# Graph attention group by group under its gather, with prefix scans along the edge rows

**Profile.** How to read it: one execution, slowest core, us unless ns; L and a number is a source line. 1 busy time by engine, 2 the same in 40 slices (tenths; PEclk the granted TensorE clock), 3 DMA queues, 4 the chain that set the end, 5 groups by cost and what they waited for, 6 DMA issues and landing times.

```text
span 2914.5 us, 33127 instructions
## 1 busy us (share of the span) xinstructions
PE 1182.6 (41%) x8854; PEld 1033.6 (35%) x8854; DVE 1241.9 (43%) x3829; ACT 295.9 (10%) x865; POOL 1728.7 (59%) x1975
## 2 busy tenths in 40 slices
PE   2445444352332323633333333364477733232333
PEld 2434444232322323333232332253376423232323
DVE  3222222251111111667767677686688721111114
ACT  1000000010000000322232220000000400000000
POOL 4777777527777776077777774502511057777772
PEclk9666666676665666866666665555599876566665
DMA  3212111121211121344444443203354821121121
GB/s 87 53 52 53 53 52 52 36 59 52 53 52 52 52 53 46 106 139 133 124 147 124 138 133 112 100 0 115 124 189 158 231 83 52 52 53 52 52 52 42
DMA packets 143789, 245.68 MB, mean 84 GB/s; under 512 B 32379, under 2 KB 101003, under 8 KB 137355
## 3 DMA queue, kind: packets, MB, share of 16 engines
q0 software_dynamic: 53248, 110.01, 14.7%
q1 hardware_dynamic: 87269, 133.62, 14.0%
q10 hardware_dynamic: 3238, 1.66, 0.2%
HBM read 191.49 MB, written 53.68 MB: 84 GB/s over the span
## 4 chain that ended last, share of the span: by engine, by line
POOL 52%; issue 22%; DVE 10%; PE 9%; DMA 4%; POOLq 1%; ACT 1%; DVEq 1%; SPq 1%; ACTq 0%
POOL ring L313 49%; PE psum L328 3%; DVE onehot L1472 3%; DVE hot L1422 3%; DMA ring<-table,idx_stage 1%; POOL pick_sum L1109 1%; PE psum L548 1%; DMA kept_rows<-ring 1%; POOL pick_sum L1111 1%; PE psum L1281 1%; PE psum L544 1%; POOL pick_sum L1108 1%; PE psum L542 1%; DVE xn L618 1%; POOL pick_sum L1112 1%
## 5 line engine op out<-in xcount | busy, mean ns | idle before, releaser
L313 POOL DMA_INDIRECT ring<-table,idx_stage x1248 | 1184.4, 949 | 620.1 <-issue 374.1
L389 DVE TENSOR_TENSOR acc<-acc,psum 128x256 f32 x75 | 31.6, 421 | 1162.7 <-PE psum L328 1162.7
L313 POOL DMA_INDIRECT ring<-in_x,idx_stage x416 | 398.0, 957 | 161.2 <-issue 125.3
L328 PE MATMUL psum<-onehot,ring 128*128 128x128 f32 x2550 | 465.2, 367 | 0.0
L328 PEld LDWEIGHTS psum<-onehot,ring 128*128 128x128 f32 x2550 | 450.9, 279 | 17.0 <-issue 17.0
L325 PE MATMUL psum<-zeros 1*128 1x256 bf16 x75 | 27.5, 366 | 956.9 <-DMA ring<-table,idx_stage 741.6
L325 PEld LDWEIGHTS psum<-zeros 1*128 1x128 bf16 x75 | 7.4, 99 | 967.9 <-issue 967.9
L1233 PE MATMUL psum<-onehot,ones 128*128 128x128 f32 x850 | 154.5, 366 | 135.6 <-ACT onehot L1186 135.6
L1233 PEld LDWEIGHTS psum<-onehot,ones 128*128 128x128 f32 x850 | 150.5, 279 | 137.2 <-issue 137.2
L349 DVE TENSOR_TENSOR onehot<-psum,key_stage 128x2176 f32<-128x2176 f32 x75 | 181.9, 2425 | 10.3
L1328 DVE SCALAR_TENSOR_TENSOR acc<-acc,kk_stage,psum 128x128 f32<-128x128 int16 x425 | 116.1, 343 | 108.9 <-PE psum L1233 108.6
(11 more groups left out here) (245 smaller groups left out, 1563.8 us busy)
## 6 DMA issues: line engine op xcount, KB each, us to landing
kept_rows<-ring SPq DMA_DIRECT2D x25, 1122.0 KB, 5.3
ring<-kept_rows SPq DMA_DIRECT2D x25, 1122.0 KB, 5.0
acc<-dst_rows SPq DMA_DIRECT2D x50, 544.0 KB, 3.7
ring<-table,idx_stage POOLq DMA_INDIRECT x1248
acc<-pair_rows SPq DMA_DIRECT2D x25, 544.0 KB, 6.2
table<-tb SPq DMA_DIRECT2D x25, 512.0 KB, 2.9
ring<-in_x,idx_stage POOLq DMA_INDIRECT x416
table<-tb SPq DMA_DIRECT2D x25, 264.0 KB, 3.4
```

The costliest lines, as they stand in the source:

```text
L313: pool.indirect_dma_start(ring[:, h, k, 0:ps.width], None, ps.table, bass.IndirectOffsetOnAxis(ap=idx_stage[:, h, k:k + 1], axis=0)).then_ ...
L328: mm = nc.tensor.matmul(bank[b][0:width, OFF[k]:OFF[k] + P], a_, b_, start=False, stop=(k == TB - 1), skip_group_check=True)
```

**Starting point.**

| what | value |
|---|---|
| median of 3 runs | 2916.43 us (2915.52 to 2916.74) |
| profiled execution: its time, its span | 2916.32 us, 2914.5 us |
| busy share PE, PEld, VectorE, ScalarE, GpSimd | 41%, 35%, 43%, 10%, 59% |
| chain that ended last | GpSimd 52%, issue 22%, VectorE 10%, PE 9%, DMA 4% |
| gather issues L313 on that chain | 49% of the span |

**Computes.**

```python
def _gat_relation(x, src, dst, rel_mask, W, b, a_src, a_dst, n):
    h = x @ W
    s_score = h @ a_src
    d_score = h @ a_dst
    e_logit = jax.nn.leaky_relu(s_score[src] + d_score[dst], SLOPE)
    e_logit = jnp.where(rel_mask, e_logit, -jnp.inf)
    sl_logit = jax.nn.leaky_relu(s_score + d_score, SLOPE)
    seg = jnp.concatenate([dst, jnp.arange(n, dtype=dst.dtype)])
    logits = jnp.concatenate([e_logit, sl_logit])
    m = jax.ops.segment_max(logits, seg, num_segments=n)
    p = jnp.exp(logits - m[seg])
    denom = jax.ops.segment_sum(p, seg, num_segments=n)
    feats = jnp.concatenate([h[src], h], axis=0)
    num = jax.ops.segment_sum(p[:, None] * feats, seg, num_segments=n)
    return num / denom[:, None] + b
...
x = _layernorm(x + _L2_gnn_ref(x, edge_index, edge_type_4, ...), axis=-1)
```

**Change tried.** The five sweeps of the attention layer become one. The ring has three slots; a group is worked on when the next one has been gathered, since an edge's segment may reach 64 edges into the neighbours. Logits are turned by PE into rows (17 tiles x 4 relations = 68 partitions, edges along the row), maxima and denominators of a segment are found by prefix scans forwards and backwards on VectorE, the shares are turned back, ScalarE scales the gathered rows in place, VectorE makes plain one-hots of all 17 tiles in one instruction, and PE sums rows and, in a second run of matmuls, shares per node. Rows are no longer stored and reloaded. GpSimd is left with the gather alone. A general path (`general(q)`) stands ahead of the loop for other inputs; with these inputs it goes once through one group. Some preparation moves ahead of the second layer. The functions `Pick`, `keep`, `max_block`, `den_block_`, `sum_block` and `sums_out` are gone.

```diff
-        ring = sb("ring", [P, 2, TB, GW])
+        ring = sb("ring", [P, 3, TB, GW])
...
-            def keep(n, h, m):
-                sp.wait_ge(A2.gathered[h], A2.gathered_by(h, m))
-                sp.dma_start(kept[bass.ds(n, 1), :, :].rearrange("o p c -> (o p) c"),
-                             ring[:, h, :, :].rearrange("p k g -> p (k g)")).then_inc(kept_in[h], 16)
...
-            def block(n, h, m, ahead):
...
-            def sums_out(n, h, m):
...
-            def max_block(n, h, m):
...
-            def den_block_(n, h, m):
...
-            def sum_block(n, h, m):
...
+            def group(q, n, h, use, tiles):
+                pool.wait_ge(staged3[h], q * SLOT_USES[h] + use + 1)
+                pool.sem_inc(pool_go, 1)
+                for k in tiles:
+                    pool.indirect_dma_start(
+                        ring[:, h, k, 0:GW], None, A2.table,
+                        bass.IndirectOffsetOnAxis(ap=idx_stage[:, h, k:k + 1], axis=0)).then_inc(gathered3[h], 16)
+            with pool.Fori(0, Q) as q:
+                group(q, 0, 0, 0, range(LEAD, TB))
+                groups(pool, lambda n, h, use, before, last: group(q, n, h, use, range(TB - TRAIL if last else TB)))
...
+            def rows_of(q, g, slot):
+                c = q * NB + g
+                act.wait_ge(same_set, c + 1 + START)
+                nc.scalar.activation(cut, same, ACT.Identity, bias=low_bias[0:RW, :], scale=-LOW).then_inc(masks_set, 1)
+                act.wait_ge(rows_less, c + 1)
+                nc.scalar.activation(p_row, p_row, ACT.Exp)
+                nc.scalar.activation(q_row, q_row, ACT.Exp).then_inc(rows_exped, 1)
+                act.wait_ge(c_chain, c * 4 + 3 + START)
+                for i, (lo_, hi_) in enumerate(CHUNKS):
+                    for k in range(lo_, hi_):
+                        last = nc.scalar.activation(ring[:, slot, k, 0:F], ring[:, slot, k, 0:F], ACT.Copy, scale=share_ahead[:, k:k + 1])
+                    last.then_inc(scaled, 1)
+                first = act.snap(c * T_)
+                with act.Fori(0, T_) as t:
+                    act.wait_ge(w_asums, first + t + 1)
+                    act.wait_ge(asum_turned, first + t + START)
+                    nc.scalar.copy(asum_row, bank[2][0:R2, 0:PAIR]).then_inc(asum_out, 1)
+                if isinstance(g, int) and g + 3 >= NB:
+                    return
+                act.wait_ge(w_sums, c * T_ + T_ + START)
+                act.wait_ge(s_kept, c + 1 + START)
+                stage_slot(g + 3, slot)
+            act.wait_ge(tails[1].normed, NBATCH + START)
+            act.wait_ge(A2.ready, NB * 16 + START)
+            with act.Fori(0, Q) as q:
+                act.wait_ge(w_sums, q * T_ * NB + START)
...
+                def body(n, h, use, before, last):
+                    keep_s(q, n, h, use)
+                    rows_of(q, n - 1, before)
+                groups(act, body)
...
+            def pick_mm(hot, used, first_node, taken_, steps, at):
+                for w in range(2):
+                    pe.wait_ge(hot[w], at + 1 + START)
+                    if w == 0:
+                        pe.wait_ge(taken_, at * steps + START)
+                        nc.tensor.matmul(bank[5][:, 0:TB * PW2], zeros16[:, 0:P], zeros16[:, 0:TB * PW2], start=True, stop=False, skip_group_check=True)
                     for k in range(TB):
...
+            def turn_in(q, g):
+                c = q * NB + g
+                pe.wait_ge(staged_rows, c + 1)
+                for i in range(3):
+                    nc.tensor.transpose(bank[0][0:RW, i * P:(i + 1) * P], z_stage[:, i * R2:i * R2 + RW], ident[:, :])
+                    nc.tensor.transpose(bank[1][0:RW, i * P:(i + 1) * P], top_stage[:, i * R2:i * R2 + RW], ident[:, :])
+                nc.tensor.transpose(bank[1][0:RW, 3 * P:4 * P], self_stage[:, R2:R2 + RW], ident[:, :]).then_inc(turned_rows, 1)
+            def turn_back(q, g):
+                pe.wait_ge(shares_set, q * NB + g + 1)
+                nc.tensor.transpose(bank[3][:, 0:RW], share_row, ident[0:RW, 0:RW]).then_inc(shares_back, 1)
+            def sums(q, g, h):
+                c = q * NB + g
+                first = pe.snap(c * T_)
+                with pe.Fori(0, T_) as t:
+                    at = first + t
+                    pe.wait_ge(acc_added, at + q + 1 + START)
+                    nc.tensor.matmul(bank[7][:, 0:PAIR], zeros16[:, 0:P], zeros16[:, 0:PAIR], start=True, stop=False, skip_group_check=True)
+                    for i, (lo_, hi_) in enumerate(CHUNKS):
+                        pe.wait_ge(scaled, c * len(CHUNKS) + (i + 1))
+                        if i == 0:
+                            pe.wait_ge(w_hot, at + 1)
+                        for k in range(lo_, hi_):
+                            mm = nc.tensor.matmul(bank[7][:, OFF[k]:OFF[k] + P], ring[:, h, k, 0:F], onehot[:, k, :], start=False, stop=(k == TB - 1), skip_group_check=True)
+                    mm.then_inc(w_sums, 1)
+                    pe.wait_ge(asum_out, at + START)
+                    nc.tensor.matmul(bank[2][:, 0:PAIR], zeros16[:, 0:P], zeros16[:, 0:PAIR], start=True, stop=False, skip_group_check=True)
+                    pe.wait_ge(c_chain, c * 4 + 4 + START)
+                    for k in range(TB):
+                        mm = nc.tensor.matmul(bank[2][0:R2, OFF[k]:OFF[k] + P], mask_f[:, k, :], onehot[:, k, :], start=False, stop=(k == TB - 1), skip_group_check=True)
+                    mm.then_inc(w_asums, 1)
+                    pe.wait_ge(asum_out, at + 1 + START)
+                    pe.wait_ge(asum_added, at + q + 1 + START)
+                    for w in range(2):
+                        tr = nc.tensor.matmul(bank[3][:, P + w * R2:P + (w + 1) * R2], asum_row[:, w * P:(w + 1) * P], ident[0:R2, 0:R2], start=True, stop=True)
+                    tr.then_inc(asum_turned, 1)
+            pe.wait_ge(targets_set, 1)
+            with pe.Fori(0, Q) as q:
+                pe.wait_ge(acc_added, q * (T_ * NB + 1) + START)
+                pe.wait_ge(asum_added, q * (T_ * NB + 1) + START)
+                nc.tensor.matmul(bank[7][:, 0:PAIR], zeros16[:, 0:P], zeros16[:, 0:PAIR], start=True, stop=True, skip_group_check=True)
+                nc.tensor.matmul(bank[3][:, P:P + 2 * R2], zeros16[:, 0:P], zeros16[:, 0:2 * R2], start=True, stop=True, skip_group_check=True).then_inc(banks_clear, 1)
+                general(q)
+                pick(q, 0)
+                pick(q, 1)
+                def body(n, h, use, before, last):
+                    turn_in(q, n - 1)
+                    if not last:
+                        pick(q, n + 1)
+                    turn_back(q, n - 1)
+                    sums(q, n - 1, before)
+                groups(pe, body)
...
+            def hot_rows(hot, used, at, loaded, loads, first_node):
+                dve.wait_ge(loaded, loads)
+                for w in range(2):
+                    dve.wait_ge(used[w], at + START)
+                    al.tensor_scalar(hotT[:, w, :], rows16, node_of[:, bass.ds(first_node + w, 1)], None, ALU.is_equal).then_inc(hot[w], 1)
...
+            def hot_pick(q, j):
+                hot_rows(pick_hot, pick_used, q * NB + j, rows_in, (q * NB + j + 1) * 16, j)
+            def take_pick(q, j):
+                at = q * NB + j
+                dve.wait_ge(pick_used[1], at + 1 + START)
+                masked_pick(j).then_inc(pick_out, 1)
+                dve.wait_ge(pick_out, at * 2 + 1 + START)
+                al.tensor_reduce(ds_edge[:, bass.ds(j * TB + 1, TB), :], picked_terms, AX, ALU.add).then_inc(pick_out, 1)
+            def logits(q, n, h, use):
+                dve.wait_ge(gathered3[h], slot_gathered_by(h, use, q))
+                dve.wait_ge(pick_out, (q * NB + n) * 2 + 2 + START)
+                zc = Chain(dve, z_chain, 2)
+                zc.begin(q * NB + n)
+                got = z_edge[:, bass.ds(n * TB + 1, TB)]
+                zc.link(al.tensor_tensor(got, ring[:, h, :, F], ds_edge[:, bass.ds(n * TB + 1, TB), 0], ALU.add))
+                zc.did(al.scalar_tensor_tensor(got, got, SLOPE, got, ALU.mult, ALU.max))
...
+            def stage_rows(q, g):
+                c = q * NB + g
+                dve.wait_ge(codes_in, (c + 1) * 16)
+                al.tensor_tensor(same, codes[:, 1:2 * P + 1], codes[:, 0:2 * P], ALU.is_equal).then_inc(same_set, 1)
+                low = rel_low[:, bass.ds(g * TB, TB + 2), :]
+                z3 = z_stage.rearrange("p (k r) -> p k r", r=R2)
+                s3 = self_stage.rearrange("p (k r) -> p k r", r=R2)
+                dve.wait_ge(z_chain, (q * NB + seen_by(g)) * 2 + 2 + START)
+                tc = Chain(dve, stage_chain, 2)
+                tc.begin(c)
+                tc.did(al.tensor_tensor(z3, low, z_edge[:, bass.ds(g * TB, TB + 2)].rearrange("p (k o) -> p k o", o=1).to_broadcast([P, TB + 2, R2]), ALU.add))
```

(241 more changed lines are left out.)

734 lines of the change are left out of this document (244 added, 490 removed).

**Predicted.** A 24 us per-group engine chain, slightly above the 21 us gather, sets the attention layer's pace: sums end near 1232 + 55 + 25 x 24 = 1887 us instead of 2256, about 370 us earlier, giving 2545 us (2465 to 2640).

**Effect.** Change in run time: -10.2%.

| | before | after |
|---|---|---|
| median | 2915.97 us (2913.16 to 2916.74) | 2618.74 us (2613.55 to 2621.53) |
| ratio | | 0.898, 95% interval 0.8965 to 0.8996 |
| profiled execution: time, span | 2916.32, 2914.5 us | 2613.55, 2611.7 us |
| attention layer: gather starts, last sums | 1232, 2256 us | 1227, 1952 us |
| the rest behind it (span less last sums) | 658.5 us | 659.7 us |

The account below looks back on a forecast made before the run.

Parts of the forecast that it names:

- what stays: Layers on either side of the attention layer: claimed to keep their time.
- the start: Attention layer, before the first group: dummy general round and two picks, an estimated 55 us.
- the engines' chain: Attention layer, each group's work passing between PE, VectorE and ScalarE: 21 to 26 us with hand-overs, likeliest 24.
- PE's sums: Attention layer, PE's summing of rows in each group: claimed to take 4.2 to 6 us.
- the share sums: Attention layer, PE's sums of shares in each group: as much as PE's sums, their moving side being as wide.
- the step from the chain to the pace: Attention layer: a group takes the chain's 24 us, a little above the gather's 21; 25 x 24 for all groups.
- the danger: Ring slots freed so late that gather and chain alternate: groups of 39 us, kernel about 3,070 us; slower had chance 0.03.
- the range: Whole kernel: between 2465 and 2640 us around the predicted 2545 us.
- PE's clock: PE in the attention layer, 0.50 in picks and 0.91 in sums before: decides where between 21 and 26 us a group lies.

**Why the forecast of 2545 us had the direction right and missed 74 us.**

**The main cause of the outcome.** Before, the attention layer needed 524 us for a gather at GpSimd's pace and then another 500 us in which no row was gathered. The change does the later sweeps' work under the gather, in 673 us for all 25 groups: the layer fell from 1024 to 725 us and the kernel by 297 us. That it is the overlap was shown by taking it away: with two ring slots in place of three, gather and work alternated and the same new work took 3232.0 us, more than the 2917.4 us of the old kernel measured beside it.

**Right: what stays.** The forecast let the other layers keep their time. The layer starts at 1227 us instead of 1232, and 659.7 us follow its last sums instead of 658.5.

**Right: the start.** For one round of the general path and the first picks it had 55 us; from 1227 to the first group at 1279 us are 52.

**Right: the engines' chain.** It put a group's chain over PE, VectorE and ScalarE at 21 to 26 us, likeliest 24. Where rows lay ready, the trace has 23.8 us from one group to the next; with four slots it was 23.9. Sizes within it were off: PE's sums took 6.3 us where 4.2 to 6 were forecast, and the share sums 3.9 us where as much as the sums was forecast because their moving side is as wide. The two errors cancel in part.

**Wrong: the step from the chain to the pace.** The forecast took the longer of gather (21 us) and chain (24) as a group's time and named the danger itself, that slots are freed so late that gather and chain alternate, but said that three slots should prevent it. They only halve the cost of it. A group is worked on only when the next one has landed, so a slot handed back feeds a landing that starts the group two places on: 23.9 us from a slot's release to the landing, and about 30 us from the landing to the next release, pass in two groups' time. That is 27.0 us a group: the 25 groups took 673 us where the forecast had 25 x 24 = 600, and these 73 us are about the whole miss. The runs showed it from each side: a fourth slot took 73 us off (2545.6 us, the time forecast), two slots made a group 54.0 us, where the forecast had priced alternating at 21 + 24 = 45, and about half of what was added to or taken off the way from landing to release appeared in a group's time, down to 23.8 us.

**Why that way took 30 us, with a chain of 24.** Two orders in queues, neither of them work. SyncE's load of the next pick's destination rows stood behind a wait for the current group's first steps, so VectorE waited about 5 us in a group; with that load issued early, the kernel took 2554.4 us. ScalarE handed the slot back only behind a copy that waits for PE's share sums; handed back first, it took 2574.0 us. With both edits it took 2538.5 us, 80 us less and not 45 + 64 = 109: the loop would then allow 22.5 us for a group, and the engines' chain of 23.8 us sets the pace. The Trainium skill, page "DMA: Bandwidth & Descriptors", section "Rules for kernel authors", says to issue a DMA early and to wait late for it; the 64 us of the early load agree.

**Luck: the range.** The forecast gave 2465 to 2640 us because PE's clock would decide where between 21 and 26 us a group lies. Groups of 26 us make 1232 + 55 + 650 = 1937 us for the layer's last sums, and so about 2597 us; the measured 2618.7 us lies in what the range had beyond that. It was the ring that set the pace: PE's granted clock was much the same, 0.69 over the groups of 27.0 us and 0.72 from 1300 to 1800 us with the fourth slot, and a group's sums took 6.3 and 6.5 us on average.

**The second half of the change.** Plain one-hots in one instruction with ScalarE scaling the rows were worth 26.6 us: with scaled one-hots, 17 instructions, the kernel took 2645.3 us, since VectorE's 4.44 us in place of 2.42 lie on the way to the release.

**Open.** That the engines' chain is the floor of 23.8 us rests on three kernels' agreement and on the timeline with four slots, where one group's sums, share sums, the next group's transposes, scans and one-hots follow one another in 23.7 us. In 500 us of it PE was busy for 294 us and no engine for more than GpSimd's 342, so this floor, too, is an order of steps and not one engine's work; no other order was run. What dropping the store and reload of the rows gave by itself was not tried, and neither was the part of PE's clock in the chain.

**What to carry to other kernels.**

In a ring of k slots where a group also needs its successor landed, a group takes at least (landing to release + release to landing) / (k - 1), and at least the longest engine chain from one group to the next; work out both before trusting "more slots than two". The formula gives 54 us for two slots and 27 for three, as measured, and 18 for four, where the chain of 23.9 us binds. The Trainium skill, page "Trainium Kernel Development and Optimization", section "Best Practices", advises to double-buffer so that DMA overlaps compute; here two slots gave no overlap at all (54.0 us a group) and three halved that (27.0 us). Hand a slot back right behind its last reader and issue a load ahead of any wait that it does not need: in queues that run in order, such a place costs time with no engine busy.

**What the runs showed of the hardware.**

- Mean durations of small VectorE instructions do not add: 17 one-hots of 0.36 us each took 4.44 us, one every 0.26 us.
- A prefix scan over 68 x 256 took 0.68 us, where an element-wise operation over the same shape took 0.42 us.
- FP32 matmuls with the same 128 moving columns took 6.4 us for 34 records with 128 weight columns (sums) and 3.9 us with 4 (share sums); the mean weight load fell from 282 to 87 ns. Whether the load alone is the cause was not tried.
